# One unrolled block for embedding and attention in a ViT layer with top-2 experts

**Profiler page.** The page is one execution under the profiler, slowest core; times in us unless marked ns, Lnnn a source line. Parts: engine busy times, 40 slices in busy tenths (PEclk is TensorE's granted clock), DMA queues, the critical chain, the costliest instruction groups (busy, mean ns, idle before and its releaser), DMA issues. The chain is left out here.

```text
span 630.1 us, 14618 instructions
## 1 busy us (share of the span) xinstructions
PE 547.9 (87%) x4334; PEld 519.1 (82%) x4335; DVE 386.0 (61%) x1240; ACT 240.3 (38%) x575; POOL 227.4 (36%) x304
## 2 busy tenths in 40 slices
PE   5547968999999999999999971089999999999992
PEld 5547956998999989999999861079999999999992
DVE  2326735497787877977868788644555545455540
ACT  1221233453654635536536382023333333333330
POOL 5258620015244153252441536303232333323232
PEclk9859979999999999999999976569999999999997
DMA  9951139201011010110110360203223232332321
GB/s 324 269 209 34 40 123 282 46 12 45 6 40 31 13 44 15 29 43 3 43 31 16 79 281 23 72 20 46 43 44 44 41 46 39 45 43 44 44 32 19
DMA packets 31284, 42.56 MB, mean 68 GB/s; under 512 B 7854, under 2 KB 28054, under 8 KB 30614
## 3 DMA queue, kind: packets, MB, share of 16 engines
q1 hardware_dynamic: 16062, 27.14, 14.9%
q0 software_dynamic: 11968, 8.09, 9.6%
q10 hardware_dynamic: 3228, 6.99, 3.1%
HBM read 29.37 MB, written 12.75 MB: 67 GB/s over the span
## 5 line engine op out<-in xcount | busy, mean ns | idle before, releaser
L1168 POOL DMA_INDIRECT out<-yout,idx x44 | 67.8, 1542 | 152.7 <-issue 98.2
L1316 PE MATMUL bank<-w2s,hidt 128*128 x528 | 93.1, 326 | 0.8 <-ACT hidt L1190 0.8
L556 POOL DMA_INDIRECT queue<-xr,sli x44 | 63.7, 1448 | 80.7 <-issue 80.4
L942 PE MATMUL bank<-tokens,wp 128*128 (+3 forms) x660 | 87.7, 286 | 3.6 <-ACTq L681 3.6
L1316 PEld LDWEIGHTS bank<-w2s,hidt 128*128 128x128 f32 x528 | 87.6, 190 | 1.0 <-issue 1.0
L942 PEld LDWEIGHTS bank<-tokens,wp 128*128 128x128 f32 (+1 forms) x660 | 79.9, 196 | 5.2 <-issue 3.8
L1248 DVE TENSOR_TENSOR ysum<-bank,b2s 128x192 f32<-128x192 f32 x44 | 15.7, 358 | 97.2 <-PE bank L1316 97.2
L1183 ACT ACTIVATE hid<-bank 128x384 f32<-128x384 f32 x88 | 38.4, 488 | 66.1 <-PE bank L1298 66.1
L365 PE MATMUL bank<-w1s 128*111 128x192 f32 x264 | 52.9, 358 | 6.7 <-DMA w1s<-in_xt 6.7
L365 PEld LDWEIGHTS bank<-w1s 128*111 128x111 f32 x264 | 48.1, 198 | 6.8 <-issue 6.4
L608 ACT COPY qk<-bank 128x444 f32<-128x444 f32 x66 | 34.9, 529 | 38.8 <-PE bank L942 38.8
(11 more groups left out here) (155 smaller groups left out, 1086.2 us busy)
## 6 DMA issues: line engine op xcount, KB each, us to landing
w1s<-in_xt SPq DMA_DIRECT2D x11, 666.0 KB, 14.5
w2s<-in_w ACTq DMA_DIRECT2D x1, 4608.0 KB, 15.0
xq<-queue SPq DMA_DIRECT2D x44, 97.0 KB, 1.9
w1s<-in_w SPq DMA_DIRECT2D x1, 3072.0 KB, 11.8
w1s<-in_w SPq DMA_DIRECT2D x2, 1536.0 KB, 20.8
resid<-hbo ACTq DMA_DIRECT2D x22, 83.2 KB
hb<-resid SPq DMA_DIRECT2D x21, 83.2 KB
out<-h SPq DMA_DIRECT2D x21, 83.2 KB
```

Source lines behind the costliest of these rows:

```text
L556: nc.gpsimd.indirect_dma_start(out=queue[:, :], out_offset=bass.IndirectOffsetOnAxis(sli[p][j][0:rows, k:k + 1], 0), in_=xr[p][j][k][0:row ...
L942: last = mm(o, *(pair[::-1] if x_stationary else pair), start=(n == 0), stop=(n == len(steps) - 1))
L1168: nc.gpsimd.indirect_dma_start(out=acc[:, :], out_offset=bass.IndirectOffsetOnAxis(idx[u][:, :], 0), in_=yout[u][:, :], in_offset=None, bo ...
L1316: last = mm(bank[7][:, 0:D], hidt[:, k, :], w2_f[:, bass.ds(e * (KH * D) + k * D, D)], start=(k == 0), stop=(k == KH - 1))
```

**Timings so far.**

| what | value |
|---|---|
| time, median of 3 | 631.47 us (630.88 to 633.02) |
| the profiled execution's own time, its span | 632.06 us, 630.1 us |
| mean granted clock of TensorE | 0.936 |
| busy over the span: PE, VectorE, ScalarE, GpSimd | 547.9, 386.0, 240.3, 227.4 us |
| 0 to 95 us (first block, start of the second): PE busy | 9.25 + 8.77 + 20.97 + 24.74 = 63.7 us |
| 355 to 400 us (last pair, routing tables): PE busy | 11.05 + 8.68 + 1.42 = 21.2 us |
| 355 to 400 us: VectorE busy | 13.25 + 18.15 + 7.91 = 39.3 us |

**Computes.**

```python
# x (64,3,96,96) -> 64 images of 36 patches of 768 values; one class token is put first: 64 x 37 = 2368 rows of D = 192
h = patches @ W.T + b                         # embedding, 768 -> 192
h = concat([cls_tok, h], axis=1)
h = h + attention(layernorm(h))               # 12 heads of 64, causal, softmax; + b_Q, b_K, b_V, b_O
n = layernorm(h)
p, idx = top_k(softmax(n @ gate_w + gate_b), 2)            # 8 experts
p = p / p.sum(-1)
h = h + sum_k p[k] * (gelu(n @ w1[idx[k]] + b1) @ w2[idx[k]] + b2)   # 192 -> 768 -> 192
```

**Patch.** Embedding and attention become one block without a meeting of the engines between them, and all 11 pairs are written out in place of a loop. The residual rows stay in SBUF (`res`); their DRAM tensor, its stores and its loads go. V is projected from `xp` itself, so that the copy `xs` of GpSimd goes. The scores of tile t + 1 are issued ahead of the transposes of tile t. A pair's two tiles are routed together: one transpose job, one gate job, one rank job, one set of VectorE operations on both tiles. Only four buffers of patches are left of eight. The memory is laid out anew, so that the two parts of w1 no longer lie over memory that is in use until the end: w1b is loaded after the embedding and split in pairs 1 to 9, one expert at a time, w1a is loaded in the course of attention and split from pair 8 on. The load of w2 still follows the last projection of V; in ScalarE's order it now stands behind the gate's exponential of the pair before.

```diff
-    resid_rows = nc.dram_tensor("resid", [NPAD, D], fp32).ap()
+        res = [resid[0:TT, t * D:(t + 1) * D] for t in range(NT)]
-        NX = 8
+        NX = 4
...
@@ the embedding @@
-                    pool.wait_ge(mv_done, t + 1)
-                    pool.tensor_scalar(ve[t % NR][:, :], mv[t % NR][:, 1:2], EPS, None, ALU.add).then_inc(pool_link, 1)
-                    pool.wait_ge(pool_link, 9 + t)
-                    pool.tensor_tensor(rs[t % NR][:, :], ve[t % NR][:, :], mhalf[0:TT, :], ALU.pow).then_inc(rs_done, 1)
-                    if t >= NR:
-                        pool.wait_ge(resid_w[t % NR], 16 * (t // NR))
-                    pool.tensor_tensor(hbo[t % NR][:, :], hraw[t % NR][:, :], bo[:, :], ALU.add).then_inc(hbo_done, 1)
-                        act.wait_ge(hbo_done, t + 1)
-                        act.dma_start(resid_rows[t * TT:(t + 1) * TT, :], hbo[t % NR][:, :]).then_inc(resid_w[t % NR], 16)
...
+                def residual(t):
+                    pool.wait_ge(xn_done, t + 1)
+                    pool.tensor_tensor(res[t], res[t], bo, ALU.add).then_inc(res_done, 1)
...
+                for t in range(NT):
+                    rstd_a(t)
+                    if t >= 1:
+                        residual(t - 1)
+                    if 4 <= t < 10:
+                        weights_low(t - 4)
...
+                for s in range(NT + 3):
+                    if s < NT:
+                        embed_out(s)
+                    if s >= 3:
+                        tokens_low(s - 3)
+                    if s < NT:
+                        embed_norm(s)
...
@@ TensorE, a pair @@
+                for i in range(NIT):
+                    t0, t1 = 2 * i, 2 * i + 1
+                    more = i < LASTP
+                    if more:
+                        qk_proj(i + 1, 0)
+                    pt_job(t0, 0)
+                    pt_job(t0, 1)
+                    if more:
+                        qk_proj(i + 1, 1)
+                    if i >= 1:
+                        o_job(t0 - 1)
+                    if not more:
+                        v_proj(t1)
+                    pt_job(t0, 2)
+                    if more:
+                        qk_proj(i + 1, 2)
+                        qk_proj(i + 1, 3)
+                        qk_proj(i + 1, 4)
+                    if i >= 1:
+                        x2_job(i - 1)
+                    if more:
+                        qk_proj(i + 1, 5)
+                    if i >= 1:
+                        gate_job(i - 1)
+                    pv_job(t0)
+                    if more:
+                        scores(t1 + 1)
+                        v_proj(t1)
+                    pt_job(t1, 0)
+                    pt_job(t1, 1)
+                    o_job(t0)
+                    pt_job(t1, 2)
+                    if more:
+                        v_proj(t1 + 1)
+                    if i >= 1:
+                        rank_job(i - 1)
+                    pv_job(t1)
+                    if more:
+                        scores(t1 + 2)
+                o_job(NT - 1)
+                x2_job(LASTP)
+                gate_job(LASTP)
+                rank_job(LASTP)
...
@@ VectorE, a pair @@
+                for i in range(NIT):
+                    t0, t1 = 2 * i, 2 * i + 1
+                    more = i < LASTP
+                    sub_max(t1)
+                    if i >= 1:
+                        o_out(t0 - 1)
+                        norm_probs(t1, lambda: o_norm(t0 - 1))
+                    else:
+                        norm_probs(t1)
+                    if i >= 1:
+                        route(i - 1)
+                    if 2 <= i <= 9:
+                        low_b(i - 2)
+                    if more:
+                        sub_max(t1 + 1)
+                    o_out(t0)
+                    if more:
+                        norm_probs(t1 + 1, lambda: o_norm(t0))
+                    else:
+                        o_norm(t0)
+                    if i >= 1:
+                        slots(i - 1)
+                    if i == 9:
+                        for n in range(3):
+                            low_a(n)
+                low_a(3)
+                o_out(NT - 1)
+                o_norm(NT - 1)
+                low_a(4)
+                low_a(5)
+                route(LASTP)
+                slots(LASTP)
                 nc.vector.tensor_copy(padtab[:, :], slot0[0:1, :]).then_inc(tables, 1)
-                weights(last_tail, 1, last_tail % 2)
                 tables_out()
-                low_parts(11, 13)
+                low_a(6)
+                low_a(7)
...
@@ ScalarE, a pair (the second half) @@
+                    zt_evac(t0, 0)
+                    zt_evac(t0, 1)
+                    if i >= 1:
+                        gate_exp(i - 1)
+                    if 1 <= i <= 8:
+                        high_b(i - 1)
+                    if more:
+                        v_evac(t1)
+                    else:
                         act.dma_start(w2s[:, :, :, :], w2[:, :, :, :]).then_inc(ld_w2, 16)
+                        high_a(3, NT)
+                    pt_evac(t1, 0)
+                    pt_evac(t1, 1)
+                    if more:
+                        exp(t1 + 1)
+                    pt_evac(t1, 2)
+                    if more:
+                        v_evac(t1 + 1)
+                    zt_evac(t1, 0)
+                    zt_evac(t1, 1)
+                    if i == 8:
+                        high_a(0, 16)
+                        high_a(5, 16, 6)
+                        high_a(6, 16, 10)
+                    if i == 9:
+                        high_a(7, 16, 14)
+                        high_a(1, 18)
+                        high_a(2, 20)
+                high_a(4, NT, 2)
+                x2_evac(LASTP)
+                gate_exp(LASTP)
```

More of the change, by code:

```diff
@@ new lines, in vit_tower_kernel @@
+        res = [resid[0:TT, t * D:(t + 1) * D] for t in range(NT)]
+        w1a = w1as[:, 0:EF].rearrange("p (e f) -> p e f", e=E)
+        w1al = w1as[:, :].bitcast(fp32r)[:, 0:EF]
+        w1ah = w1as[:, :].bitcast(fp32r)[:, EF:2 * EF]
+        assert 2 * EF <= XP + NT * D
+        with nc.sbuf_tensor("wb", [P, 2 * EF], fp32) as wb:
+            pass
+        w1bs = sb("w1bs", [P, 2 * EF])
+        NX = 4
+        XE = KF * W2T
+        xin = [wb[:, n * XE:(n + 1) * XE].rearrange("p (k t) -> p k t", k=KF) for n in range(NX)]
@@ new lines, in vit_tower_kernel @@
+        at = NX * XE
+        wtok = wb[:, at:at + KF * D].rearrange("p (k d) -> p k d", k=KF)
+        at += KF * D
+        rowb, bo = (wb[0:TT, at + n * D:at + (n + 1) * D] for n in range(2))
+        at += 2 * D
+        wtop = wb[:, at:at + 3 * HD]
+        at += 3 * HD
+        wlow = wb[:, at:at + 3 * HD]
+        at += 3 * HD
+        maskf = wb[0:TT, at:at + HB * TT]
+        at += HB * TT
+        trif = wb[0:TT, at:at + TT]
+        at += TT
+        BW = 3 * HD // 96
+        braw = wb[0:96, at:at + BW]
@@ new lines, in send_rows @@
+                def send_rows(i):
+                    p = i % 2
+                    pool.wait_ge(row_done, i + 1)
+                    pool.wait_ge(slot_done, i + 1)
+                    for j in range(2):
+                        rows = real_rows(2 * i + j)
+                        for k in range(2):
+                            c = 2 * j + k
+                            nc.gpsimd.indirect_dma_start(
+                                out=queue[:, :], out_offset=bass.IndirectOffsetOnAxis(sli[p][0:rows, c:c + 1], 0),
+                                in_=xr[p][0:rows, j, k, :], in_offset=None,
+                                bounds_check=(E + 1) * REGION - 1, oob_is_err=True).then_inc(scat[p], 16)
@@ new lines, in tokens_high, with qk_evac @@
+                def tokens_high(t):
+                    i, j = divmod(t, 2)
+                    cols = slice(j * TT, (j + 1) * TT)
+                    act.wait_ge(lt_done, t + 1)
+                    for part, rows, off in ((XHI, P, 0), (XH1, D1, P), (XHL, D1, P)):
+                        last = nc.scalar.copy(xp[0:rows, i, part, cols], bank[6 + t % 2][0:rows, off:off + TT])
+                    last.then_inc(xt_out, 1)
+                def qk_evac(i, c):
+                    act.wait_ge(qk_full, i * HC + c + 1)
+                    nc.scalar.copy(qk[:, c, :, :].rearrange("p a t -> p (a t)"), bank[c % 2][:, 0:2 * W2T]).then_inc(qk_out, 1)
@@ L701, in _, with high_a @@
[L701 to L708 removed]
+                def high_a(e, tiles, residuals=0):
+                    act.wait_ge(ld_w1a, 16)
+                    act.wait_ge(v_full, 2 * tiles)
+                    if residuals:
+                        act.wait_ge(h2_done, residuals)
+                    nc.scalar.copy(w1ah[:, e * F:(e + 1) * F], w1a[:, e, :]).then_inc(hia_done, 1)
@@ L739, in sub_max @@
                         last = nc.vector.reduce_max(mx[j][:, g * HB:(g + 1) * HB], sv, AX.X)
-                    link_att(i, last)
+                    link(last)
                     for g in range(NG):
```

(103 more changed lines are left out.)

1080 lines of the change are left out of this document (395 added, 685 removed).

**After the run.** Run time went up by 1.6%.

The changed kernel takes 642.3 us, median of 4 runs (640.7 to 642.57), beside 632.12 us (630.88 to 633.02) of the kernel before on the same chip (four runs; the table ahead of the prediction has three of them). The ratio is 1.0157, 95% interval 1.0131 to 1.0183: it is slower by 1.6%. The profiled execution took 642.48 us and its span is 640.7 us.

What follows compares the result with a forecast made beforehand. TensorE was taken to bound mid-attention, waits for the normalized tile the embedding, and latency the end. From 631.5 us, minus 10 (embedding), minus 12 (end), plus 2 (attention) gave 611.5; predicted 611 us, 8 times in 10 between 601 and 621.

Steps and rivals of the forecast that it cites:

- The step on the embedding: Embedding, first matmul to projections: 70 us in place of 80.6, a gain of 10 us.
- 2 us of load waits: Embedding: waits for loads were put at 2 us within the 70 us.
- The stores of residual rows: Embedding: GpSimd stood behind these stores, TensorE waiting once for 10.25 us; the change removes them.
- The pace: Embedding: VectorE waits for GpSimd's rstd; 2.8 us for each of 16 tiles, 3.4 for six with weight splits, 65 us.
- The meeting of the engines: Between embedding and attention: it costs 3.56 us in the kernel before.
- The step on the end: End of attention: w1's split off the path 8 to 9 us, routing two tiles together 3 to 4; 12 us gained.
- The 2 us set against attention: Attention, pairs 8 and 9: splits of w1 delay ScalarE and VectorE, a loss of 2 us.
- Mid-attention: Steady attention, 250 us: TensorE is the limit, busy 49.89 of 50 us, so the change gives nothing there.
- The rival by which probabilities come late in every pair: Attention: probabilities late for transposes, 3 us in 11 pairs, 33 us, giving 645 us; chance of any slowdown over 0.3%: 0.05.
- The load of w2: End of attention: issued later, but should land before it is needed.
- the way named as the strongest one: The rival of late probabilities in every attention pair: 33 us, giving 645 us; no chance of its own stated.

**Why the prediction was wrong.**

The forecast was 611 us (601 to 621), a gain of 20 us. Measured were 642.3 us, a loss of 10.2 us against 632.1. It missed by 31 us, about half at the start and half at the end.

**The main cause: a small load that came late.** VectorE's first embedding sum needs `row_bias` and `bo_rows`, 83 KB each. The change moved their loads from SyncE's queue, right behind the first patches, to ScalarE's queue, behind the identity. They were issued at 1.23 and 1.82 us, while SyncE handed out 5.5 MB of patches and weights (576 + 4 x 666 + 1152 + 2 x 576 KB), and the sum waited until 25.78 us. TensorE stopped for 12.8 us, and its next twelve matmuls took 4.15 us in place of 2.12, in a stretch with a granted clock of 0.57. With these two loads put back early on SyncE's queue and nothing else changed, the kernel took 625.6 us: 16.7 us back, and 1% faster than before. That one placement turned a gain into a loss. Keeping them on ScalarE's queue but ahead of the identity load gave 629.0 us. The same move in the kernel before, as the first two loads of the queue, cost nothing measurable (633.3 beside 631.6 us), so the queue as such is not the cause; the place on it is. Why the third place costs so much is not shown.

**The step on the embedding: the load waits failed, and the rest came out partly by luck.** The prediction put the embedding at 70 us from first matmul to projections, in place of 80.6, with "2 us of load waits" among them. It took 93.64 - 7.60 = 86.0 us. With the loads early it took 78.67 - 6.74 = 71.9 us. So the failed step is the 2 us for loads: the diff showed loads going to another queue, and this was not followed to who needs them first. The other terms give the right sum, but not each for itself. By the traces of the kernel before and of the one with the loads early:
- The stores of residual rows. GpSimd stood behind them once for 10.75 us (first line below) and twice for 2.3 us. From the products of the fourth tile to those of the thirteenth it took 44.0 us before and 30.6 us with the loads early, 13.4 us less.
- The pace. In the last nine tiles TensorE was the limit before, at 2.1 us a tile without a wait; that the embedding is not bound by TensorE held for the first half alone. Now each tile waits for VectorE and takes 2.5 us (2.8 was said), which loses 4.1 us. The six tiles beside the splits of weights took 3.8 us in the mean (3.4 was said).
- The meeting of the engines. It was priced at 3.56 us and gave nothing: from the end of the last tile's products to the projections it took 7.2 us before and 7.5 us with the loads early. Most of that wait was a cast of ScalarE, 2.11 us, that still stands there (second line before, third after the change), and TensorE still idles 2.76 us.

```profile
34.48 0.59 POOL L287 TENSOR_TENSOR hbo<-hraw,w1s 111x192 f32<-111x192 f32 x1 [10.75 <-DMA resid<-hbo]
...
84.37 2.11 ACT L249 CAST wp<-wraw 2x2304 fp32r<-2x2304 f32 x1
...
91.48 2.11 ACT L487 CAST wp<-wb 2x2304 fp32r<-2x2304 f32 x1
```

No run takes these parts one by one; they are read from the traces.

**The step on the end: wrong.** Taking the split of w1 off the path was to bring 8 to 9 us, routing two tiles in one chain 3 to 4 us, less 2 us lost in attention. The times from the first projection of Q and K, in us; the best kernel is the changed one with the two loads early, the last rstd ahead of the scatters and three low parts of w1 in another place:

| step | before | changed | best kernel |
|---|---|---|---|
| TensorE's last output product ends | 290.3 | 298.1 | 296.1 |
| last residual sum starts | 298.2 | 298.2 | 296.2 |
| first scatter of the last pair | 309.8 | 313.8 | 308.2 |
| last scatter ends | 316.3 | 320.9 | 315.3 |
| first product of the expert block | 322.4 | 327.0 | 321.4 |

The first row rests on these lines, of the kernel before and of the changed one:

```profile
375.44 2.17 PE L1021 MATMUL bank<-wo,zt 128*111 128x192 f32 x12 [0.54 <-ACT zt L608]
...
389.57 2.20 PE L896 MATMUL bank<-wo,zt 128*111 128x192 f32 x12 [0.48 <-ACT zt L455]
```

The split did leave the place that the prediction looked at: the last residual sum had stood 7.9 us behind its product, and now follows it at once. But TensorE came to that product 7.8 us later, so nothing was won. All of this arose in the last stretch of attention: up to the scores at 305.15 us before, 311.09 us after, the two kernels are level (217.8 and 217.5 us from the first projection). The 2 us set against attention are thus the second term that was mis-sized. And the routing chain from the last residual sum to the first scatter became 3.9 us longer (15.6 for 11.7 us), where it was to be 3 to 4 us shorter. Three things stand behind this, and GpSimd is in all of them.
- GpSimd's order. Two tiles are routed together, so the four scatters of pair 9 go out at once, at 391.3 to 397.8 us, and the rstd of the last tile (one over its standard deviation, which its norm needs) stands behind them though its input is there at 392.8 us. With the rstd ahead of the scatters the kernel took 638.3 us, 4.0 us less.
- The same order one pair earlier, and low parts beside it. Three low parts of w1, 2.69 us of subtractions, still stood in VectorE's order where the last pair begins and has no projections left to hide them; TensorE idled 5.6 us there, and 4.2 us with the three moved away. They acted through GpSimd: the scatter that started beside them took 2.94 us with them and 1.49 us without, and the rest of the gap is again an rstd behind four scatters, those of pair 8. No experiment took this wait away; in the best kernel it is still 4.2 us long. The next twelve output products took 4.05 us, in the changed and in the best kernel, where twelve had taken 2.12 us ahead of the gap: the clock of the changed kernel was 0.66 in that stretch.
- The end runs through GpSimd's scatters. In the kernel before and the changed one the expert block's first read of the queue is issued 4.1 us after the last scatter ends. Moving the three low parts behind the tables, where VectorE has nothing else to do, gave nothing (641.8 us), since five subtractions beside a scatter made it 4.64 us long. With all other fixes in, the scatter beside them took 5.59 us and the kernel 624.5 us; with the three moved to a gap in which GpSimd sends nothing, 2.06 us and 621.7 us (2.0 us less by the ratios to the kernel before).

The best kernel takes 621.7 us, 1.5% faster than before (ratio 0.9825 to 0.9867). Of the 10 us still missing to 611, 9 are at the end: projections to expert block take 399.97 - 78.60 = 321.4 us there, where 312.4 were forecast. There the slots of the last pair are known at 382.8 us, but its first scatter goes out at 386.82 us: GpSimd sends the four scatters of pair 9 until 385.21 us and then copies the rows. Eight scatters follow each other from 377.07 to 393.89 us, and the first rows of an expert are asked for 4.1 us later. The prediction priced VectorE's chain at the end and did not look at GpSimd's.

**What was right.** Mid-attention neither gained nor lost: a pair takes 25.4 us after and 25.2 before. The rival by which probabilities come late in every pair did not happen. The load of w2, issued at 380.4 us in place of 359.6, landed after 14.7 us, long before its first product at 431.8 us. The expert block is unchanged (220.3 and 220.1 us). The loss did not come by the way named as the strongest one.

The Trainium skill, DMA: Bandwidth & Descriptors, section "Issuing engines are not separate DMA queues", says that all issuing engines share the same 16 DMA engines, so that a second issuer saves only the time of issuing. This case agrees: with the two loads on ScalarE's queue the core moved 313 GB/s in its first 16 us, with them on SyncE's 307 GB/s, and moving 166 KB to the second issuer made them later, not earlier.

**What to carry to other kernels.**

When a change moves a load to another issuing engine, follow the bytes that are already queued there and beside it, and name the first instruction that waits for it. Small loads that the first tile needs go right behind the first patches or ahead of other loads of their queue, and the share of a second queue is not to be counted on. When work is batched (two tiles routed at once), write down the program order of every engine for the last two iterations, GpSimd's too: a batch of scatters is a block that small work queues behind. Where one such wait is found, look for it one iteration earlier as well. Filling an idle engine is only free if no engine on the path shares something with it.

**What the runs showed of the hardware.**

- A third small load on ScalarE's queue came late beside 5.5 MB on SyncE's. In the changed kernel the last of 230 KB on it landed at about 25.8 us after issues at 0.78 to 1.82 us, some 9 GB/s by these numbers, while the core moved 313 GB/s in its first 16 us. The first load issued landed in 4.4 us. In the last 4 us of the wait the DMA engines had a share of only 0.22 and 0.15, so a full SyncE queue does not explain all of it.
- VectorE's subtractions of two SBUF tiles (128 x 768, fp32) hold up GpSimd's indirect DMAs that start beside them. A scatter mostly takes 1.36 to 1.5 us by itself, 1.92 to 3.13 us beside two such subtractions, 2.94 us beside three, and 4.64 and 5.59 us beside five in a row. In eleven such scatters the extra time over 1.37 us is the time that the subtractions still had to run at its start, less at most 0.13 us: 0.55 us extra with 0.68 us to run, 1.57 with 1.59, 4.22 with 4.34. A scatter already under way is not held up: one that had begun 0.58 us before two subtractions took 1.40 us, and another, 0.66 us before five, 1.37 us. The Trainium skill, GPSIMD Engine Reference, section "1. Specifications", has the rule that GpSimd's SBUF interfaces are shared with VectorE, with contention for VectorE instructions with two SBUF inputs. The trace agrees with it, in the issue of indirect DMAs; no run here separates the interfaces from another cause.
- A gap of TensorE cost more than its length. After an idle stretch of 12.8 us the clock was 0.57 for the 16 us around it, and after one of 5.6 us it was 0.66 over 20 us (0.50 from 375 to 385 us, though TensorE was busy for 8.8 of these 10 us); twelve matmuls of the same form took 4.15 for 2.12 us and 4.05 for 2.12 us. 1.0 is the level of 2.4 GHz, and 0.5 that of 1.2 GHz.
